# Half-size steps for the down products, smaller GpSimd operations and a redrawn order in a four-layer graph network

**Trace summary.** One profiled execution on the slowest core, in us unless ns is written; L12 is line 12 of the kernel. 1 busy time (PEld: TensorE's weight loads), 2 busy tenths in 40 slices (PEclk: granted clock), 3 DMA queues, 4 the chain that ended last, 5 costly groups with the idle time before them and its releaser, 6 DMA issues. The chain is left out here.

```text
span 444.2 us, 7622 instructions; the slowest of 8 cores (436.4 to 444.2 us)
## 1 busy us (share of the span) xinstructions
PE 377.4 (85%) x2674; PEld 241.3 (54%) x2674; DVE 317.4 (71%) x911; ACT 248.2 (56%) x452; POOL 105.2 (24%) x126
## 2 busy tenths in 40 slices
PE   6887999999898199968848999948999998999585
PEld 5442242353236177735637666637676674758473
DVE  5896764626427955686699779689926839879877
ACT  2424456544961583533827655676655545765785
POOL 4330240323200233470225160032310202020100
PEclk9998999999999589996969999988999999999999
DMA  7457969652000040522000400000000000000002
GB/s 216 141 115 188 274 109 268 65 171 96 0 1 2 0 48 1 110 38 91 1 0 2 49 0 1 1 1 0 3 1 0 1 1 1 1 0 1 3 0 96
DMA packets 22661, 23.34 MB, mean 53 GB/s; under 512 B 7120, under 2 KB 18528, under 8 KB 22368
## 3 DMA queue, kind: packets, MB, share of 16 engines
q1 hardware_dynamic: 18288, 19.57, 16.0%
q0 software_dynamic: 4208, 3.28, 6.0%
q10 hardware_dynamic: 128, 0.02, 0.0%
HBM read 22.96 MB, written 3.15 MB: 59 GB/s over the span
## 5 line engine op out<-in xcount | busy, mean ns | idle before, releaser
L1702 DVE TENSOR_TENSOR arena<-g_full,arena 128x512 f16<-128x512 f32 x48 | 35.2, 739 | 46.1 <-ACT g_full L1381 24.1
L1381 ACT ACTIVATE arena<-U,b_col 128x512 f16<-128x512 f32 x48 | 33.0, 687 | 57.5 <-PE U L437 46.8
L418 POOL TENSOR_TENSOR rstd<-ve,minus_half 128x4 f32<-128x4 f32 x20 | 21.6, 1078 | 156.5 <-DVE mean_neg L557 156.3
L435 PE MATMUL Y<-weights_hi,arena 128*128 128x256 f16 x192 | 52.9, 276 | 4.9 <-DVE arena L1702 4.9
L1242 ACT ACTIVATE arena<-U 128x512 f32<-128x512 f32 x64 | 36.0, 596 | 36.7 <-PE U L825 36.1
L437 PE MATMUL Y<-weights_hi,arena 128*128 128x256 f16 x192 | 52.9, 276 | 0.0
L436 PE MATMUL Y<-weights_lo,arena 128*128 128x256 f16 x192 | 52.9, 276 | 0.0
L435 PE MATMUL G<-arena 128*128 128x256 f16 x160 | 44.9, 280 | 4.4 <-DVE arena L1660 2.0
L1048 PE MATMUL P<-ident,probs 128*128 128x128 f32 x160 | 26.2, 296 | 24.4 <-DVE arena L1649 16.0
L436 PE MATMUL G<-arena 128*128 128x256 f16 x160 | 44.8, 280 | 0.0
L437 PE MATMUL G<-arena 128*128 128x256 f16 x160 | 44.7, 279 | 0.0
(11 more groups left out here) (272 smaller groups left out, 916.0 us busy)
## 6 DMA issues: line engine op xcount, KB each, us to landing
arena<-in_L_gnn_W SPq DMA_DIRECT2D x5, 1024.0 KB, 7.7
weights_hi<-in_L_gnn_W POOLq DMA_DIRECT2D x6, 512.0 KB, 9.2
qk_parts<-arena SPq DMA_DIRECT2D x8, 256.0 KB, 5.8
arena<-qk_parts SPq DMA_DIRECT2D x12, 128.0 KB, 3.6
x<-in_x SPq DMA_DIRECT2D x2, 512.0 KB, 7.6
z<-in_adj SPq DMA_DIRECT2D x1, 1024.0 KB, 9.8
probs<-in_adj SPq DMA_DIRECT2D x1, 1024.0 KB, 7.0
mask_self<-in_L_gnn_W SPq DMA_DIRECT2D x1, 1024.0 KB, 14.4
```

The costliest lines, as they stand in the source:

```text
L418: nc.gpsimd.tensor_tensor(rstd[:, s, :], ve[:, s, :], minus_half[:, :], ALU.pow)\
L435: nc.tensor.matmul(dst, ah, bh, start=start, stop=False, skip_group_check=True)
L1381: nc.scalar.activation(dst, U[c % 2][:, :], ACT.Gelu, bias=b1_col[:, l, c:c + 1]).then_inc(g_ready[s], 1)
L1702: v.tensor_tensor(GL[:, c % RING, :], G32[:, c % 2, :], GH[:, c % RING, :], ALU.subtract)\
```

**Old kernel.**

| | before |
|---|---|
| median of three (lowest to highest) | 445.91 us (445.84 to 446.53) |
| the profiled execution: its time, span of its slowest core | 445.84 us, 444.2 us |
| spans of the eight cores | 436.4 to 444.2 us |
| TensorE matmuls busy, share of the span | 377.4 us, 85% |
| VectorE busy | 317.4 us, 71% |
| ScalarE busy | 248.2 us, 56% |
| GpSimd busy | 105.2 us, 24% |
| mean granted TensorE clock of the slowest core | 0.957 |

**Reference program.**

```python
h = relu(layernorm(x)); x = x + L0(h, adj, Wq, Wk, Wv, Wo)        # 8 heads, masked softmax
h = relu(layernorm(x)); x = x + L1(h, adj, ...)                   # the block of the change
h = relu(layernorm(x)); x = x + L2(h, adj, W, b, attn)            # one head, softmax, elu
h = relu(layernorm(x)); x = x + L3(h, adj, W, a)                  # one head, softmax, elu

def L1(x, ...):                                                   # x: 512 x 256 for each graph
    for l in range(3):
        si, sj = x @ attn_w[l, :d], x @ attn_w[l, d:]
        attn = softmax(where(mask, leaky(si[:, :, None] + sj[:, None, :] + attn_b[l]), -inf))
        h = layernorm(x + attn @ x, g1[l], beta1[l])
        ff = gelu(h @ W1[l] + b1[l]) @ W2[l] + b2[l]              # 256 -> 1024 -> 256
        x = layernorm(h + ff, g2[l], beta2[l])
    return x
```

**Modification.** Each down product becomes two steps of the order, each with two of the four row tiles (6 matmuls), so that a feed-forward has 32 steps in a thread in place of 22 (30 of them for up and down products), and the order has 456 items in place of 396. The matmuls are the same. The low parts of three of the four late weight blocks are made in 24 operations of 256 columns in place of 12 of 512, at steps of stream 0 that a table gives. The last beta2 is added tile by tile, in eight operations at steps of a table, in place of two operations behind the first feed-forward. ORDER is redrawn over all of its length, and with it go the steps of some pieces of the first block: a group of four score tiles, a transpose of row maxima, a spread of sums, the projections of stream 0 for the second half of its heads, and the turn of its mask.

```diff
--- before.py
+++ after.py
@@ -61,7 +61,7 @@
 TILES = HG * NT
 GROUPS = STREAMS * NH // HG
 ROW_LEAD = TILES + 8
-QUADS_AT = (0, 4, 8, 12, 14, 15, 20, 24, 27, 32)
+QUADS_AT = (0, 4, 8, 12, 14, 15, 20, 25, 27, 32)
 ROW_AT = tuple(sorted([*range(-ROW_LEAD, 0)] + [at + i for at in QUADS_AT[:2] for i in range(HG)]
                       + [at + i for at in QUADS_AT[2:] for i in (0, 1, 2, 2)]))
 K_STACK = 3 * DK
@@ -71,13 +71,13 @@
 LAST_STEP = LAST_TILE + 10
 VALUES_AFTER = 6
 TAKE_AFTER = 18
-TOP_AT = (-5, 10, 18, 35)
-SPREAD_AFTER = (21, 21, 24, 20)
-
-
-
-QK_0_AT = (-21, -12)
-V_0_AT = (-13, -8)
+TOP_AT = (-7, 11, 18, 35)
+SPREAD_AFTER = (21, 21, 24, 21)
+
+
+
+QK_0_AT = (-21, -11)
+V_0_AT = (-8, -6)
 TURN_L2W_AT = 29
 SEED_AT = 36
 STAT_1_AT = -13
@@ -88,7 +88,10 @@
 WARM_UP = 16
 WARM_TURN = 7
 RING = 4
-MASKS_0_T_AT = -17
+LATE_CASTS_AT = (24, 32, 77)
+LATE_SPLITS_AT = (31, 32, 33, 33, 35, 37, 37, 41, 46, 47, 51, 51, 53, 53, 53, 60, 97, 98, 102, 102, 103, 108, 111, 111)
+BETA_AT = ((58, 71, 80, 96), (42, 66, 81, 106))
+MASKS_0_T_AT = -21
 MASKS_1_AT = 7
 MASKS_1_T_AT = 12
 
@@ -108,11 +111,12 @@
 
 
 
-ORDER = ("22222222020020022222022202022022220202002020002222201011011011011101011001110010",
-         "10101100000100000100010111011111001111101110101011011000010110110010010101111011",
-         "10011100000100100000000010001001110111001111111011101110011010000101101100101011",
-         "00111011101011010000000000010000100001011011111011011111111001111100010010000101",
-         "0000000010100111011110110111111111010100000101000101111010101001101011111111")
+ORDER = ("22220220202202022202220202222022220020202022020022210011011011011011011010101000",
+         "10000001000101001010000001001000011101111101111111101011111110001111111001000101",
+         "10100010111010111011010111000000001000100000000000000100001001101111111111101110",
+         "11011111111111010010010001011011000101011011101110011100000000100000010000000000",
+         "10010000010101111111111110111111111111011011011001001000001100000000001101101111",
+         "10110111111111010100001001000101100011111001101011111111")
 
 
 def build(nc, x, adj, Wq, Wk, Wv, Wo, attn_w, attn_b, W1, b1, W2, b2, g1, beta1, g2, beta2,
@@ -289,7 +293,7 @@
         tail_steps = steps("T", *[""] * (2 * (NT + 2) - 1))
         norm_steps = steps("", "N")
         turn_steps = steps("NXU", "XU")
-        forward_steps = steps(*[""] * 5, *["Y"] * (2 * (NC + 2) - 5), "Y", "Y")
+        forward_steps = steps(*[""] * 7, *["Y"] * (3 * (NC + 2) - 7), "Y", "Y")
         dense_steps = steps("UH", "UGH", "PGH", "PGH", "PG", "")
         elu_steps = steps("", "")
         wh_steps = steps("GP")
@@ -340,8 +344,9 @@
         KIND = {W_TAIL: "tail"} | {W_UP + l: "up" for l in range(L1N)} | {W_DOWN + l: "down" for l in range(L1N)}
         LOADS_TO = {W_TAIL: 2} | {blk + l: l + 1 for blk in (W_UP, W_DOWN) for l in range(L1N)}
         CASTS_TO = LOADS_TO | {W_TAIL: 1}
-        PIECES = [(W_TAIL, 2)] + [(blk, c) for blk in (W_UP, W_DOWN) + LATE
-                                               for c in range(4)]
+        HALVED = LATE[1:]
+        PIECES = [(W_TAIL, 2)] + [(blk, c) for blk in (W_UP, W_DOWN, W_UP + 1) for c in range(4)] \
+            + [(blk, c) for blk in HALVED for c in range(8)]
         SPLIT_START = [(2, 1), (5, 4), (20, 4), (37, 4)]
         SPLIT_AT = [i0 + c for i0, n in SPLIT_START for c in range(n)]
         LO_DONE = {blk: max(p for p, (b, _) in enumerate(PIECES) if b == blk) + 1 for blk, _ in PIECES}
@@ -363,8 +368,8 @@
             return k, s, HG * g + q, q, j
 
         def piece(blk, c):
-            return WH[:, blk, c * 512:c * 512 + 512], WL[:, blk, c * 512:c * 512 + 512], \
-                SLOT[blk][:, c * 512:c * 512 + 512]
+            n = 256 if blk in HALVED else 512
+            return WH[:, blk, c * n:c * n + n], WL[:, blk, c * n:c * n + n], SLOT[blk][:, c * n:c * n + n]
 
         def group_at(i, after):
 
@@ -741,12 +746,12 @@
                         last = nc.gpsimd.tensor_tensor(XL[s][:, t, :], XN[s][:, t, :], XH[s][:, t, :], ALU.subtract)
                     last.then_inc(xlo_ready[s], 1)
 
-                def shift_x(s):
-
-                    pool.wait_ge(g2_ready, 32)
-                    pool.wait_ge(y_ready[s], NT * 2)
-                    nc.gpsimd.tensor_tensor(X[s][:, :, :], X[s][:, :, :],
-                                            beta2_bc[:, L1N - 1, :].unsqueeze(1).to_broadcast([P, NT, D]), ALU.add)\
+                def add_beta(s, t):
+
+                    if t == 0:
+                        pool.wait_ge(g2_ready, 32)
+                        pool.wait_ge(y_ready[s], NT * 2)
+                    nc.gpsimd.tensor_tensor(X[s][:, t, :], X[s][:, t, :], beta2_bc[:, L1N - 1, :], ALU.add)\
                         .then_inc(shifted, 1)
 
                 def rank1(s, use):
@@ -755,21 +760,28 @@
                     lower_x(s, use)
                     yield from idle(2)
 
-                def late_weights(s, l):
-
-                    for i in range(len(forward_steps)):
-                        if (s, l, i) == (0, 0, 0):
-                            pool.wait_ge(sT_ps, LAST_TILE)
-                            cast_block(W_DOWN + 1, 0, W2[1])
-                        if (s, l, i) == (0, 0, 10):
-                            pool.wait_ge(pv_done, NT * GROUPS)
-                            pool.wait_ge(o_lo[1], 2)
-                            cast_block(W_UP + 2, 0, W1[2])
-                        if (s, l, i) == (0, 1, 0):
-                            cast_block(W_DOWN + 2, 0, W2[2])
-                        for blk, at in ((W_DOWN + 1, (0, 0, 6)), (W_UP + 2, (0, 0, 16)), (W_DOWN + 2, (0, 1, 8))):
-                            if (s, l) == at[0:2] and 0 <= i - at[2] < 4:
-                                split(blk, i - at[2])
+                def late_weights(k):
+
+                    if k == LATE_CASTS_AT[0]:
+                        pool.wait_ge(sT_ps, LAST_TILE)
+                        cast_block(W_DOWN + 1, 0, W2[1])
+                    if k == LATE_CASTS_AT[1]:
+                        pool.wait_ge(pv_done, NT * GROUPS)
+                        pool.wait_ge(o_lo[1], 2)
+                        cast_block(W_UP + 2, 0, W1[2])
+                    if k == LATE_CASTS_AT[2]:
+                        cast_block(W_DOWN + 2, 0, W2[2])
+                    for at, (blk, c) in zip(LATE_SPLITS_AT, PIECES[-3 * 8:]):
+                        if at == k:
+                            split(blk, c)
+
+                def woven(s):
+                    for k, _ in enumerate(later(s)):
+                        if s == 0:
+                            late_weights(k)
+                        for t in range(NT):
+                            if BETA_AT[s][t] == k:
+                                add_beta(s, t)
                         yield
 
                 def later(s):
@@ -781,16 +793,14 @@
                         norm(s, 2 + 2 * l, XN[s])
                         yield
                         yield from idle(1 + len(turn_steps))
-                        yield from late_weights(s, l)
+                        yield from idle(len(forward_steps))
                         norm(s, 3 + 2 * l)
-                        if l == 0:
-                            shift_x(s)
                     norm(s, 8, X[s])
                     yield from idle(2 + len(turn_steps) + len(dense_steps) + len(tail_steps) + len(elu_steps))
                     norm(s, 9, X[s])
                     yield from idle(2 + len(turn_steps) + 1 + len(rank1_steps) - 2 + len(tail_steps) + len(elu_steps))
 
-                weave(later, heads)
+                weave(woven, heads)
 
             @block.tensor
             def _(pe):
@@ -1101,18 +1111,19 @@
                                     skip_group_check=True)
                         last.then_inc(seed_ps[s], 1)
 
-                    def down(c):
-
-                        if c == 0:
+                    def down(c, half):
+
+                        if c == 0 and half == 0:
                             seed()
                         pe.wait_ge(glo_ready[s], NC * l + c + 1)
                         pe.wait_ge(g_ready[s], 2 * (NC * l + c + 1))
                         w = slice(c * D, c * D + D)
-                        for t in range(NT):
+                        for t in range(2 * half, 2 * half + 2):
                             g = slice(t * P, t * P + P)
                             last = mm3(YB[t // 2][:, (t % 2) * D:(t % 2) * D + D], GH[:, c % RING, g], GL[:, c % RING, g],
                                        WH[:, W_DOWN + l, w], WL[:, W_DOWN + l, w], False, c == NC - 1)
-                        last.then_inc(down_done[s], 1)
+                        if half:
+                            last.then_inc(down_done[s], 1)
 
                     keep_warm("forward", s, l)
                     pe.wait_ge(w_lo, LO_DONE[W_DOWN + l])
@@ -1121,7 +1132,10 @@
                             up(c)
                         yield
```

(13 more changed lines are left out.)

**Effect.** New time over old: 0.9817, so faster.

The changed kernel takes 437.35 us (median of four executions, 437.27 to 439.10) beside 445.88 us: ratio 0.9817, 95% interval 0.9800 to 0.9833, 8.5 us faster. The prediction had the direction; its 442.0 us had half of the gain, and the time lies just outside its range. The ratios leave out executions in which the cores of a die show a lower granted clock and a longer span.

What follows compares the result with a forecast made beforehand. TensorE was taken to set the pace, busy 85% of the span and otherwise nearly always waiting for VectorE from 180 us on. Half of 5 to 10 us kept, about 4 us, gave 442.0 us, range 437.5 to 446.8 us.

Steps and rivals of the forecast that it cites:

- GpSimd's long operations slow VectorE's dot products, and with the add of beta2 that makes TensorE's wait of 4.9 us: At TensorE's wait for a gelu piece's low part: GpSimd's long operations delay VectorE by 5.0 us on the path.
- the term of 2.9 us: Three VectorE dot products in that hole, each 1.37 us instead of 0.42 beside GpSimd's weight subtractions: 3 x 0.95 us lost.
- The term of 2.1 us: VectorE's operation on four columns in that hole, 2.23 us long beside the add of beta2: about 2.1 us lost.
- 3 to 5 us of the hole, 1 to 2 us of clock, and half of the sum kept: Gains at the 4.9 us wait and the slower clock behind it; of 5 to 10 us in all, about 4 us kept.
- Smaller operations help: On GpSimd, halved weight operations and quartered beta2 operations, moved off the dot products, help remove 3 to 5 us of the hole.
- Half down steps let the other stream in earlier and may save 1 to 3 us: Other stream's short TensorE work enters 0.65 us earlier; the 16.0 us of waits for attention weights' low parts may shrink 1 to 3.
- The redrawn order as the risk: Overlapping VectorE stretches of both streams, or one more hole like that of 7.4 us, give about 449 us; slower: 0.16.

**Why the prediction had the side and half of the size.**

**The main cause.** GpSimd works its queue in order. In the kernel before, the load of the up weights of the third layer was issued late (181.4 us on the slowest core), and the reciprocal square root that stream 0's next layer needs stood behind the subtractions that waited for this load, until 197.1 us, 7 us after its input was ready. The change puts the load and the subtractions ahead of it before stream 1's norm: the load goes out at 165.3 us, and the root is taken at 189.4 us, as soon as its input is there. The stretch between the first two ends of feed-forwards shrinks from 31.5 to 23.2 us, 8.3 of the 10.1 us that this core gained. Undoing only this place in the changed kernel, with every size left fine, gave 448.8 us, about 11 us more than the changed kernel's 437.35 and slower than the kernel before. Made alone in the kernel before, the same move brings the stretch to 23.5 us on all cores, but the kernel only to about 444.1 us, because a dot product now stands still for 3.9 us on one core, where TensorE waits 3.8 us, and the next stretch stays at 50.3 to 50.7 us.

**The step that failed: GpSimd's long operations slow VectorE's dot products, and with the add of beta2 that makes TensorE's wait of 4.9 us.** The prediction added 2.9 us for three dot products and 2.1 us for an operation on four columns. The dot products did take 1.37 us each for 0.42, but under a wait: VectorE still stood idle for 1.0 us behind them, until the root was there, and its row of the operation on four columns says so with "[1.00 <-POOL rstd L418]". At full speed they would have ended 2.9 us earlier, and VectorE would have waited 3.9 us. So the term of 2.9 us cost nothing, and in its place stands the late root, which the prediction did not have. The term of 2.1 us was right: behind the late root the operation on four columns took 2.23 us beside the add of beta2, and in the changed kernel it takes 0.17. It counts only behind a late root, though: with the load moved early in the kernel before and the add still whole, the operation took 0.17 us as well. That the dot products' term came close to the 3.9 us of the root was luck. In the new order with GpSimd's program of before (long operations, late load) the dot products ran at 0.42 us, VectorE waited 9.2 us for the root, and TensorE's hole was 10.3 us.

**3 to 5 us of the hole, 1 to 2 us of clock, and half of the sum kept.** The hole went from 4.9 to 0.9 us, as forecast. The clock was sized too small: of the 8.3 us that the stretch lost, TensorE's idle time makes 4.8 us (5.8 before, 1.0 after) and its busy time 3.5 us (25.6 before, 22.2 after, for the same products). The granted clock had fallen after TensorE's idle wait of 4.9 us, to 0.59 in the first 5 us from 200 us on and 0.73 in the next; in the changed kernel it is 1.00 there. Halving the sum was the second error of size: both terms lay in one stretch on the path, and no later wait took them back (all behind the third end changed by +0.5 us).

**Smaller operations help.** Probably true, and small: with the place kept and all sizes undone the kernel took 439.7 us, 2.3 us more than the changed one, but only 1.1 us more when each is set beside the kernel before as measured with it, and the intervals overlap. The rows have 1.3 us of it on every core: 23.5 and 49.7 us for the stretches from the first to the second and from the second to the third end of a feed-forward, which take 23.2 and 48.7 us in the changed kernel. One part shows: the whole add of beta2 held stream 1's first dot product for 2.02 us in the kernel before and 1.44 us in this one; with beta2 added in tiles it takes 0.42. The Trainium skill, "SBUF — State Buffer", section "Who interferes with whom", says that VectorE and GpSimd share a pair of ports which is an exclusive lock, that a VectorE instruction with two SBUF inputs contends with a GpSimd instruction that reads SBUF, and that the order of issue decides which of them blocks. The trace agrees for this case: the dot product of 1.44 us, which began under the add, ended 0.3 us behind it.

**Half down steps let the other stream in earlier and may save 1 to 3 us.** They save nothing measurable: with whole down products in the same order the kernel took 437.7 us (ratio to the kernel before 0.983; 0.982 with halves), and the waits that they were to shorten, 16.0 us before, came to 13.7 us without and 13.5 us with them.

**The redrawn order as the risk.** It was neither a risk of overlap nor a source of speed alone. With the old GpSimd program it cost 4 us (450.0 us), because it moves stream 1's norm and the load behind it some 4.5 us later (the load from 181.4 to 186.1 us). With the new program it was worth about 5 us, because it absorbs a stall that the program brings: GpSimd now subtracts back to back at 165 us, where VectorE takes two constant dot products (of beta2 with the attention weights), and one of these sometimes stands still for 4.96 us. Where it was the first of the two in the old order, TensorE waited 4.1 and 4.3 us, with a granted clock of 0.66 and 0.68 in the 5 us from 170 us on, and the kernel took about 442.3 us. On three cores of kernels in the new order the first dot product stood still as well, for 4.96, 3.94 and 3.93 us, and TensorE waited 0.87, 0.73 and 0.59 us. With the new program and the two dot products taken four pieces later, the old order gave 438.0 us, as good as the new one within the intervals: the gain needs neither the new order nor the half steps. Every constant dot product that stood still had begun while GpSimd issued the load just ahead of its subtractions, and no other took over 1.4 us; why that decides is not known.

**What to carry to other kernels.**

Read what ended an engine's idle time before reading how long its instructions took: an instruction that is slow under a wait costs nothing, as the dot products of 1.37 us here. In an in-order queue, look at what stands behind an instruction that waits for a load, and issue the load and the work for it ahead of short, urgent instructions by more than the load's time. A hole in TensorE can cost its width and a lower clock behind it (4.8 and 3.5 us here), and an order is only as good as the queues that it was drawn with: change both together, and test them crossed. Work moved away from one wait can cause another: with the load and the subtractions moved alone, the stretch of up to 31.5 us came down to 23.5 us on every core, and the kernel gained about 2 us.

**What the runs showed of the hardware that was not expected.**

One dot product of VectorE (128x256, two SBUF inputs) took 4.96 us in place of 0.42, while seven GpSimd subtractions of 256 columns (0.63 us each) ran back to back, and 3.9 us beside three of 512 columns. The page "SBUF — State Buffer" of the Trainium skill, section "Who interferes with whom", calls the ports that the two engines share an exclusive lock and says, of VectorE's 2-port modes, that whoever issues first has them for the whole instruction while the other blocks. Here the dot product began, by the profile, 0.25 us before the row's first subtraction and stayed blocked over the whole row, and others that began inside such a row took 0.9 us, in the same execution; the measurement decides. The nine kernels' traces, eight cores each, have 144 of these constant dot products. All 13 that began while GpSimd issued the load just ahead of its row took 3.8 to 5.0 us, all 52 that began while a subtraction ran took 0.9 to 1.4 us, and the other 79 took 0.4 us. This is a pattern of the rows and not a cause: no run moved only the moment of the beginning, and VectorE's subtractions of gelu pieces do not follow it, as one that began inside a row took 4.51 us. The same loads landed at different times on the cores of one execution: in the kernel before, GpSimd's subtractions of the third layer's up weights began at 186.1 us on core 0 and at 192.0 us on core 3, 7.4 and 10.7 us behind the issue of their load.
